# Attention over cached keys: another route for the 32x32 key blocks, and two more weight pieces on GpSimd

## The chip, the cores and the metric

The kernel runs on 1 core of one Trainium2 chip. The metric is device time of one execution in microseconds (us); the median over three runs before the change is 1196.74 us (1196.16 to 1200.01). A core has TensorE (matmul), VectorE, ScalarE, GpSimd and SyncE, each with its own instruction stream; they are ordered by semaphores alone. SyncE here only issues DMAs.

## The reference

The input x has 8 batches of 128 tokens with 512 features, all in float32. Two parts are added to it one after the other:

- Part 1 is a low-rank product per batch, chosen by an adapter number: x = x + (x B^T) A^T.
- Part 2 is attention: x = x + (softmax(q k^T / sqrt(128) + mask) v) Wo. There are 32 query heads and 8 key heads of 128 features, so 8 groups of four query heads. q and k are projections of x with RMS norm and rotary embedding. The keys and values of a batch are 512 rows of a paged cache (16 pages of 32 rows, named by a table), of which those below the batch's length count, and the 128 new rows.

## The kernel before

A float32 matmul is done as three matmuls on float32r pieces: each operand is split into a high part (rounded by ScalarE as it copies) and a low part (raw minus high, done by VectorE or GpSimd), and high x high, high x low and low x high are added up in PSUM.

The work is 64 steps: 8 groups of heads, and in each the 8 batches. Step s has group s // 8, batch s % 8 and slot s % 2 of the double buffers. One loop, `bodies`, runs i from -2 to 64, and in body i each engine does parts of several steps in an order written out by hand: `before` = i - 1 (output projection, accumulation into `acc`), i (weighing the values), `after` = i + 1 (scores and softmax), `ahead` = i + 2 (projections, norm, rotation, keys), `fetched` = i + 3 (gather of cached keys and values).

What the change touches, in the order of one step's keys:

- GpSimd's `gather` (L920) fetches 128 rows x 4 KB of the cache into `kv_raw[slot]` by an indirect DMA (L929). It stands in each body behind `split_values` (L938), which writes `v_hi` (L943) and `v_lo` (L945) and waits until TensorE has weighed the values of the step before.
- SyncE's `move_blocks` (L284) then issues 16 DMAs of 16 KB (L293), one for each 32x32 place, which bring the blocks of the 128x512 keys into the transposed order, in the one buffer `key_blocks` (the space of `lora_bt`). They wait for the gather and, as the buffer is single, for the transpose of the step before.
- VectorE's `turn_blocks` (L691) transposes within the 32x32 blocks (L696), into `key_turned` (the space of `lora_at`). It is early in each body, ahead of `lo_probs` 0 and 1 (L708, L711), which write `pt_lo`, for which TensorE's `weigh_values` (L408, its matmuls are on L324 to L326) waits.
- ScalarE's `split_keys` and GpSimd's `lo_keys` (L950) split the turned keys into `kt_hi` and `kt_lo`.

A group's weights are split in ten pieces: 0 and 1 for k and v, 2 to 5 for q, 6 to 9 for the output projection. ScalarE makes the high part of each, and `lo_weights` (L254, L258) the low part on VectorE or GpSimd. `POOL_PIECES` (L95) names GpSimd's. Pieces 0 to 4 of the next group are made in the body of a group's batch 5, piece 5 in that of batch 6, piece 6 of the group itself at batch 0, and pieces 7 to 9 at batch 1. The raw weights of a group come by two loads of SyncE, 1.5 MB behind batch 1's moves (L307) and 1 MB behind batch 6's (L310). A body of batch b holds the accumulation of the step before it at its end, and the keys' transpose for two steps ahead at its start.

Of the kernel before, what the change touches and what calls it, by code (L numbers as in the profile page):

```python
# [16 lines left out]
F32 = mybir.dt.float32  # L17
# [6 lines left out]
P = 128  # L24
# [4 lines left out]
CH = HID // P  # L29
TOK = NB * P  # L30
PAGES, PSIZE, NPP = 64, 32, 16
L = NPP * PSIZE
KT = L // P
NK = L + P
HALF = NK // 2
ADAPTERS, RANK = 8, 16
RUNS = PSIZE // KT
STEPS = HK * NB
QW = REP * P
KVW = 2 * P  # L40
# [51 lines left out]


KV_PIECES, IN_PIECES, PIECES = CH // 2, CH // 2 + CH, CH // 2 + CH + REP
POOL_PIECES = (2, 4, 9)  # L95


def pool_share(pieces):
# [8 lines left out]
def program(nc, consts, meta, norm_w, x_t, lora_b, lora_a, w_qkv, w_o, kv, out):  # L107
    ctx = ExitStack()
    with ctx:
        def sb(name, shape, dt=F32):  # L110
            return ctx.enter_context(nc.sbuf_tensor(name, shape, dt))
# [4 lines left out]
        def sem(name):  # L116
            return ctx.enter_context(nc.semaphore(name))
# [7 lines left out]
        positions = sb("positions", [P, NB])  # L125
        chosen = sb("chosen", [P, NB])
        lora_bt = sb("lora_bt", [P, CH, P])
        key_blocks = lora_bt[:].rearrange("p c n -> p (c n)")
        lora_at = sb("lora_at", [P, HID])
        down = sb("down", [P, TOK])  # L130
        xt_hi = sb("xt_hi", [P, CH, TOK], F32R)
# [12 lines left out]
        from_run = sb("from_run", [P, KT - 1])  # L144
        head_row = sb("head_row", [P, 1])
        rows_now = sb("rows_now", [P, 2], I32)
        kv_raw = sb("kv_raw", [P, 2, KT + 1, KVW])
        key_turned = lora_at
        kt_hi = sb("kt_hi", [P, NK], F32R)
        kt_lo = sb("kt_lo", [P, NK], F32R)  # L150
        v_hi = sb("v_hi", [P, 2, KT + 1, P], F32R)
# [71 lines left out]
        kq_lo, p_lo, o_lo, acc_done = sem("kq_lo"), sem("p_lo"), sem("o_lo"), sem("acc_done")  # L223
        masked, bias_ready, inv_ready = sem("masked"), sem("bias_ready"), sem("inv_ready")

        blocks_moved, blocks_turned, keys_hi, keys_lo = (
            sem("blocks_moved"), sem("blocks_turned"), sem("keys_hi"), sem("keys_lo"))
        v_hi_ready = sem("v_hi_ready")
        v_split, k_summed, k_ready, q_ready, p_scaled = (
            sem("v_split"), sem("k_summed"), sem("k_ready"), sem("q_ready"), sem("p_scaled"))  # L230
# [3 lines left out]
        def gather_count(s):  # L234

            return 16 * (s.at // 2 + 1)
# [17 lines left out]
        def lo_weights(engine, split, group, piece):  # L254

            engine.wait_ge(w_hi_ready, group * PIECES + (piece + 1))
            raw, hi, lo = weight_piece(piece)
            engine.tensor_tensor(lo, raw, hi.bitcast(F32), ALU.subtract).then_inc(split, 1)  # L258
# [7 lines left out]
        @block.sync  # L266
        def _(sp):
            sp.dma_start(meta_i[:], meta).then_inc(meta_loaded, 16)
            sp.dma_start(const[:, C_FREQ:C_ALL], consts[:, C_FREQ:C_ALL]).then_inc(columns_loaded, 16)
            sp.dma_start(lora_bt[:], lora_b).then_inc(lora_b_loaded, 16)  # L270
            half = TOK // 2
            for c in range(0, CH, 2):
                sp.dma_start(xt[:, c:c + 2, 0:half], x_t[:, c:c + 2, 0:half]).then_inc(x_loaded[c // 2], 16)
            sp.dma_start(lora_at[:], lora_a).then_inc(lora_a_loaded, 16)
            sp.dma_start(norms[:], norm_w).then_inc(norm_loaded, 16)

            w_first = w_qkv[0].rearrange("p (c n) -> p c n", c=CH)
            w_in = w_raw[:].rearrange("p (c n) -> p c n", c=CH)
            sp.dma_start(w_in[:, :, QW:WQKV], w_first[:, :, QW:WQKV]).then_inc(kv_w_loaded, 16)
            sp.dma_start(const[:, 0:C_FREQ], consts[:, 0:C_FREQ]).then_inc(const_loaded, 16)  # L280
            sp.dma_start(xt[:, :, half:TOK], x_t[:, :, half:TOK]).then_inc(x_loaded[2], 16)
            sp.dma_start(w_in[:, :, 0:QW], w_first[:, :, 0:QW]).then_inc(w_loaded, 16)

            def move_blocks(s):  # L284

                sp.wait_ge(gathered[s.slot], gather_count(s))
                if s.at == 0:
                    sp.wait_ge(down_done, 2)
                else:
                    sp.wait_ge(blocks_turned, s.count(1, 0))  # L290
                for j in range(P // 32):
                    for a in range(P // 32):
                        sp.dma_start(key_blocks[32 * j:32 * j + 32, :].rearrange("p (q a c) -> p q a c", q=KT, a=P // 32)[:, :, a, :],  # L293
                                     kv_raw[32 * a:32 * a + 32, s.slot, 0:KT, 32 * j:32 * j + 32]).then_inc(blocks_moved, 16)

            move_blocks(Step(0))

            def body(i):
                fetched = i + 3
                if i.at == -1:  # L300
                    wait_weights(sp, 0, IN_PIECES)
                    sp.dma_start(w_raw[:, 0:REP * HID], w_o[0]).then_inc(w_loaded, 16)
                if fetched.real:
                    move_blocks(fetched)
                if i.real and i.batch == 1 and i.group + 1 < HK:
                    wait_weights(sp, i.group, PIECES)
                    sp.dma_start(w_raw[:], w_qkv[i.group + 1]).then_inc(w_loaded, 16)  # L307
                if i.real and i.batch == NB - 2 and i.group + 1 < HK:
                    wait_weights(sp, i.group + 1, IN_PIECES)
                    sp.dma_start(w_raw[:, 0:REP * HID], w_o[i.group + 1]).then_inc(w_loaded, 16)  # L310

            bodies(body)
            for b in range(NB):

                sp.wait_ge(acc_done, STEPS - NB + b + 1)
                sp.dma_start(out[b], acc[:, b, :]).then_inc(out_stored, 16)
            sp.wait_ge(out_stored, NB * 16)
# [341 lines left out]
        def _(dve):  # L659
# [30 lines left out]

            def turn_blocks(s):  # L691

                dve.wait_ge(blocks_moved, s.count(256, 256))
                if s.at:
                    dve.wait_ge(keys_lo, s.count(1, 0))
                nc.vector.transpose(key_turned[:], key_blocks).then_inc(blocks_turned, 1)  # L696

            def lo_new_key(s):
                dve.wait_ge(kq_hi, s.count(2, 1))
# [133 lines left out]
            def body(i):  # L833
# [32 lines left out]
                    invert_sum(after, 1)  # L866
                if in_used:
                    lo_weights(nc.vector, w_lo_dve, i.group + 1, 0)
                if out_used_before:
                    lo_weights(nc.vector, w_lo_dve, i.group, 8)  # L870
                if i.at == -2:
                    mask_keys(range(0, NB // 2))
                if i.real:
# [27 lines left out]
                if ahead.real:  # L901
                    lo_new_key(ahead)
                    lo_queries(ahead)
                if in_used:
                    lo_weights(nc.vector, w_lo_dve, i.group + 1, 3)
                if out_used:
                    lo_weights(nc.vector, w_lo_dve, i.group, 6)
                if i.real:
# [10 lines left out]
        def _(pool):  # L919
            def gather(s):  # L920

                pool.wait_ge(blocks_moved, (s - 2).count(256, 256))
                pool.wait_ge(v_split, (s - 2).count(1, 1))
                if s.batch == 0:
                    pool.wait_ge(head_row_ready, s.at // NB)
# [87 lines left out]
            def body(i):  # L1013
# [7 lines left out]
                if i.at == -2:  # L1021
                    rope_tables(1, 2, k_rope_ready)

                    for piece in POOL_PIECES[:2]:
                        lo_weights(nc.gpsimd, w_lo_pool, 0, piece)
                    rope_tables(0, 0, rope_ready)
                if ahead.real:
# [11 lines left out]
                if after.real:  # L1039
                    scale_probs(after, 1)  # L1040
                if out_used_before:
                    lo_weights(nc.gpsimd, w_lo_pool, i.group, 9)
                if ahead.real:
                    sum_q(ahead)
# [5 lines left out]
                if ahead.real:  # L1050
                    lo_keys(ahead)
                if in_used:
                    lo_weights(nc.gpsimd, w_lo_pool, i.group + 1, 4)
                if i.at == -1:
                    lo_weights(nc.gpsimd, w_lo_pool, 0, 9)

            bodies(body)
# [41 lines left out]
```

## Time and profile before

| | us |
|---|---|
| median of three runs | 1196.74 |
| the profiled execution's own time | 1197.25 |
| its span, from first to last instruction | 1195.4 |
| TensorE busy in matmuls | 1116.4 |
| VectorE busy | 924.3 |
| ScalarE busy | 756.0 |
| GpSimd busy | 724.0 |

The profile follows one execution. An engine's idle time is put down to what ended it ("<-"). Engines are named PE (TensorE matmul), PEld (its weight loads), DVE (VectorE), ACT (ScalarE), POOL (GpSimd) and SPq (SyncE's queue). A matmul's end is modelled. Idle time of an engine that is not the bottleneck costs nothing in itself. A chain of waits goes back from the last instruction to whatever released each one.

### The profile page before, as it was taken

Reading aid. Unit: us, or ns where it says so; the run is one execution under the profiler, and the core shown is the slowest. Engines: PE = TensorE matmul, PEld = TensorE weight load, DVE = VectorE, ACT = ScalarE, POOL = GpSimd, SP = SyncE. Lnnn points to the kernel's source line nnn. Section 1 sums busy time; section 2 is a strip of 40 time slices with the busy share of each in tenths; the row PEclk is TensorE's granted clock in tenths of the full one; section 3 lists DMA queues with packets and bytes.
Section 4 is the critical chain, followed back from the end, with each engine's and each line's share of the span. In section 5 each row is a group of like instructions: output and inputs, shape, how many; then the busy total and the mean of one; then the engine's idle time right before and its main releaser. Section 6 shows DMA issues by size and latency. Waiting matters only on the chain.

```text
span 1195.4 us, 21138 instructions
## 1 busy us (share of the span) xinstructions
PE 1116.4 (93%) x6464; PEld 969.5 (81%) x6464; DVE 924.3 (77%) x2680; ACT 756.0 (63%) x2144; POOL 724.0 (61%) x829
## 2 busy tenths in 40 slices
PE   5779999999999999999999999999999999999997
PEld 2568887888888888888888888888888888888886
DVE  8777788778868778787877778787787877878774
ACT  3365576666656567666757657666676756766663
POOL 7564665665755666565665657565565646756651
PEclk9899999999999999999999999999999999999999
DMA  5213212232122321331221321323123231132120
GB/s 199 66 34 101 51 36 84 50 89 51 48 72 51 103 46 39 85 101 39 50 84 37 102 50 36 86 50 104 36 50 85 43 96 48 36 86 50 37 70 27
DMA packets 163089, 77.96 MB, mean 65 GB/s; under 512 B 149280, under 2 KB 149920, under 8 KB 161056
## 3 DMA queue, kind: packets, MB, share of 16 engines
q1 hardware_dynamic: 153760, 43.05, 15.6%
q0 software_dynamic: 9216, 33.56, 8.8%
q8 instruction: 52, 0.85, 0.3%
q14 instruction: 61, 0.50, 0.1%
HBM read 57.67 MB, written 2.10 MB: 50 GB/s over the span
## 4 chain that ended last, share of the span: by engine, by line
PE 18%; SPq 13%; DMA 10%; issue 3%; POOL 3%; DVE 3%; ACT 1%; POOLq 0%; ACTq 0%
SPq L293 13%; DMA kv_raw<-kv,rows_now 7%; DMA lora_bt<-kv_raw 3%; PE proj_ps L324 3%; PE score_ps L390 3%; PE proj_ps L326 3%; PE proj_ps L325 3%; PE turn_ps L404 2%; PE o_ps L324 2%; PE o_ps L326 2%; PE o_ps L325 1%; POOL v_lo L945 1%; DVE pt_lo L711 1%; POOL v_hi L943 1%; ACT probs L549 1%
## 5 line engine op out<-in xcount | busy, mean ns | idle before, releaser
L972 POOL TENSOR_SCALAR probs<-probs,row_inv 128x640 f32<-128x640 f32 x256 | 207.2, 811 | 299.4 <-DVE row_inv L733 299.2
L549 ACT ACTIVATE probs<-probs,row_bias,inv_rms 128x640 f32<-128x640 f32 x256 | 234.9, 918 | 138.0 <-DVE row_bias L728 137.6
L544 ACT ACTIVATE pt_hi<-turn_ps 128x512 fp32r<-128x512 f32 x320 | 188.4, 590 | 157.1 <-PE turn_ps L404 157.1
L711 DVE TENSOR_TENSOR pt_lo<-turn_ps,pt_hi 128x512 fp32r<-128x512 f32 x320 | 213.0, 679 | 24.7 <-ACT pt_hi L544 22.4
L721 DVE CUSTOM_DVE_ANT_0 probs<-score_ps,mask 128x640 f32<-128x640 f32 x256 | 208.7, 815 | 8.0 <-PE score_ps L390 1.1
L324 PE MATMUL proj_ps<-wqkv_hi,xt_hi 128*128 128x256 f32 (+1 forms) x512 | 181.7, 355 | 7.1 <-DVE xt_lo L825 7.1
L404 PE MATMUL turn_ps<-const,probs 128*128 128x128 f32 x1280 | 182.7, 274 | 1.4 <-POOL probs L972 1.2
L324 PE MATMUL o_ps<-pt_hi,v_hi 128*128 128x512 f32 x320 | 135.6, 424 | 49.6 <-DVE pt_lo L711 49.2
L326 PE MATMUL proj_ps<-wqkv_hi,xt_lo 128*128 128x256 f32 (+1 forms) x512 | 175.2, 342 | 0.0
L325 PE MATMUL proj_ps<-wqkv_lo,xt_hi 128*128 128x256 f32 (+1 forms) x512 | 174.3, 340 | 0.0
L404 PEld LDWEIGHTS turn_ps<-const,probs 128*128 128x128 f32 x1280 | 154.0, 141 | 20.4 <-POOL probs L972 1.4
L390 PE MATMUL score_ps<-kt_hi,qt_hi 128*128 128x320 f32 x512 | 127.2, 330 | 3.0 <-DVE qt_lo L705 3.0
L326 PE MATMUL o_ps<-pt_hi,v_lo 128*128 128x512 f32 x320 | 126.5, 395 | 0.0
L325 PE MATMUL o_ps<-pt_lo,v_hi 128*128 128x512 f32 x320 | 126.1, 394 | 0.0
L967 POOL TENSOR_TENSOR q_cos<-q_cos,q_sin 128x512 f32<-128x512 f32 x64 | 83.0, 1297 | 61.7 <-DVE q_sin L667 61.7
L390 PE MATMUL score_ps<-kt_hi,qt_lo 128*128 128x320 f32 x512 | 117.1, 310 | 0.0
L390 PE MATMUL score_ps<-kt_lo,qt_hi 128*128 128x320 f32 x512 | 116.6, 309 | 0.0
L324 PEld LDWEIGHTS o_ps<-pt_hi,v_hi 128*128 128x128 f32 x320 | 60.2, 188 | 66.8 <-issue 58.4
L324 PEld LDWEIGHTS proj_ps<-wqkv_hi,xt_hi 128*128 128x128 f32 x512 | 98.5, 192 | 18.7 <-DVE xt_lo L825 7.9
L325 PEld LDWEIGHTS proj_ps<-wqkv_lo,xt_hi 128*128 128x128 f32 x512 | 98.8, 193 | 11.8 <-issue 0.2
L324 PE MATMUL proj_ps<-wo_hi,ot_hi 128*128 128x512 f32 x256 | 106.5, 416 | 1.4 <-DVE ot_lo L716 1.4
L326 PEld LDWEIGHTS proj_ps<-wqkv_hi,xt_lo 128*128 128x128 f32 x512 | 98.2, 192 | 11.6
(107 smaller groups left out, 2382.9 us busy)
## 6 DMA issues: line engine op xcount, KB each, us to landing
lora_bt<-kv_raw SPq DMA_DIRECT2D x1024, 16.0 KB
w_raw<-w_qkv SPq DMA_DIRECT2D x7, 1536.0 KB, 6.8
w_raw<-w_o SPq DMA_DIRECT2D x8, 1024.0 KB, 5.1
out<-acc SPq DMA_DIRECT2D x8, 256.0 KB, 2.2
probs<-x_t SPq DMA_DIRECT2D x2, 512.0 KB, 4.9
probs<-x_t SPq DMA_DIRECT2D x1, 1024.0 KB, 10.6
w_raw<-w_qkv SPq DMA_DIRECT2D x1, 1024.0 KB, 13.7
kv_raw<-kv,rows_now POOLq DMA_INDIRECT x64, 4.5
```

The source lines that it names most:

```text
L293: sp.dma_start(key_blocks[32 * j:32 * j + 32, :].rearrange("p (q a c) -> p q a c", q=KT, a=P // 32)[:, :, a, :], kv_raw[32 * a:32 * a + 32 ...
L324: nc.tensor.matmul(ps_out, w_hi, m_hi, start=first, stop=False)
L325: nc.tensor.matmul(ps_out, w_hi, m_lo, start=False, stop=False)
L326: return nc.tensor.matmul(ps_out, w_lo, m_hi, start=False, stop=last)
L390: last = nc.tensor.matmul(score_ps[:, h % 2, half, 0:HALF], q[:, head], k[:, half * HALF:(half + 1) * HALF], start=(n == 0), stop=(n == 2))
L404: last = nc.tensor.transpose(turn_ps[:, k % 2, h * P:(h + 1) * P], probs[:, s.slot, h, k * P:(k + 1) * P], ident)
L544: nc.scalar.activation(pt_hi[:, (s.at + k) % 2, :], turn_ps[:, k % 2, :], ACT.Copy).then_inc(p_hi, 1)
L549: nc.scalar.activation(row, row, ACT.Exp, bias=row_bias[:, s.slot, h:h + 1], scale=inv_rms[:, s.slot, h:h + 1], accum_out=row_sum[:, s.slo ...
L711: nc.vector.tensor_tensor(pt_lo[:, slot, :], turn_ps[:, k % 2, :], pt_hi[:, slot, :].bitcast(F32), ALU.subtract).then_inc(p_lo, 1)
L721: nc.vector.tensor_tensor_reduce(probs[:, s.slot, h, :].rearrange("p (a n) -> p a n", a=2), score_ps[:, h % 2, :, 0:HALF], mask[:, s.batch ...
L967: nc.gpsimd.tensor_tensor(q_cos[:], q_cos[:], q_sin[:], ALU.add).then_inc(q_ready, 1)
L972: nc.gpsimd.tensor_scalar(row, row, row_inv[:, s.slot, h:h + 1], 1.0, ALU.mult, ALU.mult).then_inc(p_scaled, 1)
```

## The change

The blocks of a step's keys go out to a DRAM scratch `key_rows[slot]` with one store (256 KB, 512 B runs) and come back with four loads (64 KB each, 512 runs of 128 B, one load for each 32 of the key's features). There are two buffers for them, `lora_bt` and the first half of `down`, so loads wait for the transpose of two steps before and for their own store. The gather waits for the store of two steps before rather than for the moves. `POOL_PIECES` grows by 3 and 8: GpSimd makes them behind `lo_keys` at batch 5 and ahead of q's sum at batch 1 (in the first group, in bodies -2 and -1), and VectorE does them no more.

```diff
-POOL_PIECES = (2, 4, 9)
+POOL_PIECES = (2, 3, 4, 8, 9)
...
+        key_rows = nc.dram_tensor("key_rows", (2, P, KT * P), F32, kind="Internal").ap()
         key_turned = lora_at
+        key_blocks = [lora_bt[:].rearrange("p c n -> p (c n)"), down[:, 0:L]]
...
-            def move_blocks(s):
+            def store_keys(s):
                 sp.wait_ge(gathered[s.slot], gather_count(s))
+                if (s - 2).real:
+                    sp.wait_ge(keys_loaded[s.slot], 64 * (s.at // 2))
+                sp.dma_start(key_rows[s.slot].rearrange("p (q n) -> p q n", q=KT),
+                             kv_raw[:, s.slot, 0:KT, 0:P]).then_inc(keys_stored, 16)
+
+            def load_keys(s):
                 if s.at == 0:
                     sp.wait_ge(down_done, 2)
+                elif s.at == 1:
+                    sp.wait_ge(up_done, 2 * CH)
                 else:
-                    sp.wait_ge(blocks_turned, s.count(1, 0))
-                for j in range(P // 32):
-                    for a in range(P // 32):
-                        sp.dma_start(key_blocks[32 * j:32 * j + 32, :].rearrange("p (q a c) -> p q a c", q=KT, a=P // 32)[:, :, a, :],
-                                     kv_raw[32 * a:32 * a + 32, s.slot, 0:KT, 32 * j:32 * j + 32]).then_inc(blocks_moved, 16)
+                    sp.wait_ge(blocks_turned, (s - 2).count(1, 1))
+                sp.wait_ge(keys_stored, s.count(16, 16))
+                rows = key_rows[s.slot].rearrange("(a x) (q n) -> x q a n", x=BLOCK, q=KT)
+                for j in range(P // BLOCK):
+                    part = slice(j * BLOCK, (j + 1) * BLOCK)
+                    sp.dma_start(key_blocks[s.slot][part, :].rearrange("x (q a c) -> x q a c", q=KT, c=BLOCK),
+                                 rows[:, :, :, part]).then_inc(keys_loaded[s.slot], 16)
...
                 if fetched.real:
-                    move_blocks(fetched)
+                    store_keys(fetched)
+                    load_keys(fetched)
...
             def turn_blocks(s):
-                dve.wait_ge(blocks_moved, s.count(256, 256))
+                dve.wait_ge(keys_loaded[s.slot], 64 * (s.at // 2 + 1))
                 if s.at:
                     dve.wait_ge(keys_lo, s.count(1, 0))
-                nc.vector.transpose(key_turned[:], key_blocks).then_inc(blocks_turned, 1)
+                nc.vector.transpose(key_turned[:], key_blocks[s.slot]).then_inc(blocks_turned, 1)
...
             def gather(s):
-                pool.wait_ge(blocks_moved, (s - 2).count(256, 256))
+                pool.wait_ge(keys_stored, (s - 2).count(16, 16))
```

On VectorE the calls `lo_weights(..., i.group, 8)` at batch 1 and `lo_weights(..., i.group + 1, 3)` at batch 5 go. On GpSimd:

```diff
                 if out_used_before:
+                    lo_weights(nc.gpsimd, w_lo_pool, i.group, 8)
                     lo_weights(nc.gpsimd, w_lo_pool, i.group, 9)
                 if ahead.real:
                     sum_q(ahead)
...
                 if ahead.real:
                     lo_keys(ahead)
                 if in_used:
+                    lo_weights(nc.gpsimd, w_lo_pool, i.group + 1, 3)
                     lo_weights(nc.gpsimd, w_lo_pool, i.group + 1, 4)
                 if i.at == -1:
+                    lo_weights(nc.gpsimd, w_lo_pool, 0, 8)
                     lo_weights(nc.gpsimd, w_lo_pool, 0, 9)
```

## Rows read from the trace of the kernel before

**Rows 1.** Busy time by stretch: length, engines' busy us, granted clock, DMA share, GB/s.

```profile
104.26:1162.14 1057.88, 1016.71 (x6002) 893.60 (x6001) 827.84 (x2450) 695.87 (x1990) 653.82 (x748) 1.00 0.25 63
```

**Rows 2.** Waits, whole span: who, for whom, total us, times, longest.

```profile
DVE lora_at L696 <- DMA lora_bt<-kv_raw: 59.6, 47, 3.3
PE o_ps L324 <- DVE pt_lo L711: 49.2, 44, 2.7
```

**Rows 3.** Timeline of a late step: start, duration, instruction, idle before it and releaser.

```profile
633.67 0.69 DVE L737 TENSOR_TENSOR acc<-proj_ps,acc 128x512 f32<-128x512 f32 x1 [0.75 <-PE proj_ps L326]
638.96 1.03 POOL L929 DMA_INDIRECT kv_raw<-kv,rows_now  x1 [0.38 <-POOL rows_now L926]
639.01 0.71 DVE L696 STREAM_TRANSPOSE lora_at<-lora_bt 128x512 f32<-128x512 f32 x1 [1.43 <-DMA lora_bt<-kv_raw]
640.45 0.47 PE L324 MATMUL o_ps<-pt_hi,v_hi 128*128 128x512 f32 x1 [0.82 <-DVE pt_lo L711]
651.44 0.69 DVE L737 TENSOR_TENSOR acc<-proj_ps,acc 128x512 f32<-128x512 f32 x1 [0.74 <-PE proj_ps L326]
```

**Rows 4.** Timeline of a step whose blocks are in time.

```profile
705.30 0.69 DVE L737 TENSOR_TENSOR acc<-proj_ps,acc 128x512 f32<-128x512 f32 x1 [0.73 <-PE proj_ps L326]
...
709.13 0.70 DVE L696 STREAM_TRANSPOSE lora_at<-lora_bt 128x512 f32<-128x512 f32 x1
...
722.02 0.69 DVE L737 TENSOR_TENSOR acc<-proj_ps,acc 128x512 f32<-128x512 f32 x1 [0.75 <-PE proj_ps L326]
```

**Rows 5.** Chain of waits, 636 to 660: start, us, what.

```profile
638.96 4.33 DMA kv_raw<-kv,rows_now
...
654.22 1.84 DMA lora_bt<-kv_raw
```

**Rows 6.** Issue ns of L316, L279, L282; us to landing of L316, L273, L929.

```profile
L316 SPq DMA_DIRECT2D out<-acc x8: 332/382/588, 1148.5 to 1193.0; - x8
DMA to landing us min/median/max: 2.0/2.2/3.2
...
L279 SPq DMA_DIRECT2D w_raw<-w_qkv x1: 688/688/688, 4.1 to 4.1; - x1
...
L282 SPq DMA_DIRECT2D w_raw<-w_qkv x1: 970/970/970, 6.2 to 6.2; - x1
...
DMA to landing us min/median/max: 3.8/4.9/6.0
...
DMA to landing us min/median/max: 4.2/4.5/7.7
```

**Rows 7.** Busy time while only blocks move.

```profile
645.00:653.00 8.00, 8.00 (x48) 6.96 (x47) 6.63 (x21) 6.41 (x20) 4.67 (x5) 1.00 0.16 25
```

**Rows 8.** Timeline of GpSimd at a batch 1.

```profile
805.03 1.29 POOL L258 TENSOR_TENSOR wo_lo<-w_raw,wo_hi 128x512 fp32r<-128x512 f32 x1
...
809.20 0.80 POOL L972 TENSOR_SCALAR probs<-probs,row_inv 128x640 f32<-128x640 f32 x1 [1.62 <-DVE row_inv L733]
```

**Rows 9.** Timeline from batch 5 into batch 6, of two groups.

```profile
597.66 0.69 DVE L737 TENSOR_TENSOR acc<-proj_ps,acc 128x512 f32<-128x512 f32 x1
599.88 1.75 POOL L258 TENSOR_TENSOR wqkv_lo<-w_raw,wqkv_hi 128x512 fp32r<-128x512 f32 x1
602.41 1.56 POOL L945 TENSOR_TENSOR v_lo<-kv_raw,v_hi 128x640 fp32r<-128x640 f32 x1
603.01 1.51 DVE L258 TENSOR_TENSOR wqkv_lo<-w_raw,wqkv_hi 128x512 fp32r<-128x512 f32 x1
605.26 0.47 PE L324 MATMUL o_ps<-pt_hi,v_hi 128*128 128x512 f32 x1 [1.77 <-DVE pt_lo L711]
...
1027.56 0.79 DVE L258 TENSOR_TENSOR wqkv_lo<-w_raw,wqkv_hi 128x512 fp32r<-128x512 f32 x1
1029.09 0.47 PE L324 MATMUL o_ps<-pt_hi,v_hi 128*128 128x512 f32 x1 [0.17 <-DVE pt_lo L711]
```

**Rows 10.** Timeline of TensorE ahead of the first accumulation.

```profile
91.67 0.47 PE L324 MATMUL o_ps<-pt_hi,v_hi 128*128 128x512 f32 x1 [2.66 <-DVE pt_lo L711]
```

More of the change, by code:

```diff
@@ L37 @@
 RUNS = PSIZE // KT
+BLOCK = 32
 STEPS = HK * NB
@@ L127, in program @@
         lora_bt = sb("lora_bt", [P, CH, P])
-        key_blocks = lora_bt[:].rearrange("p c n -> p (c n)")
         lora_at = sb("lora_at", [P, HID])
@@ L224, in program @@
         masked, bias_ready, inv_ready = sem("masked"), sem("bias_ready"), sem("inv_ready")
-        blocks_moved, blocks_turned, keys_hi, keys_lo = (
-            sem("blocks_moved"), sem("blocks_turned"), sem("keys_hi"), sem("keys_lo"))
+        keys_stored, keys_loaded = sem("keys_stored"), [sem("keys_loaded0"), sem("keys_loaded1")]
+        blocks_turned, keys_hi, keys_lo = sem("blocks_turned"), sem("keys_hi"), sem("keys_lo")
         v_hi_ready = sem("v_hi_ready")
@@ L282, in _ @@
             sp.dma_start(w_in[:, :, 0:QW], w_first[:, :, 0:QW]).then_inc(w_loaded, 16)
-            def move_blocks(s):
+            def store_keys(s):
                 sp.wait_ge(gathered[s.slot], gather_count(s))
+                if (s - 2).real:
[3 more added lines that the diff above has]
+            def load_keys(s):
                 if s.at == 0:
                     sp.wait_ge(down_done, 2)
-                else:
-                    sp.wait_ge(blocks_turned, s.count(1, 0))
-                for j in range(P // 32):
-                    for a in range(P // 32):
-                        sp.dma_start(key_blocks[32 * j:32 * j + 32, :].rearrange("p (q a c) -> p q a c", q=KT, a=P // 32)[:, :, a, :],
-                                     kv_raw[32 * a:32 * a + 32, s.slot, 0:KT, 32 * j:32 * j + 32]).then_inc(blocks_moved, 16)
-            move_blocks(Step(0))
+                elif s.at == 1:
+                    sp.wait_ge(up_done, 2 * CH)
+                else:
+                    sp.wait_ge(blocks_turned, (s - 2).count(1, 1))
[5 more added lines that the diff above has]
+                                 rows[:, :, :, part]).then_inc(keys_loaded[s.slot], 16)
+            store_keys(Step(0))
+            load_keys(Step(0))
             def body(i):
@@ L868, in body @@
                     lo_weights(nc.vector, w_lo_dve, i.group + 1, 0)
-                if out_used_before:
-                    lo_weights(nc.vector, w_lo_dve, i.group, 8)
                 if i.at == -2:
@@ L903, in body @@
                     lo_queries(ahead)
-                if in_used:
-                    lo_weights(nc.vector, w_lo_dve, i.group + 1, 3)
                 if out_used:
@@ L1022, in body @@
                     rope_tables(1, 2, k_rope_ready)
-                    for piece in POOL_PIECES[:2]:
+                    for piece in POOL_PIECES[:3]:
                         lo_weights(nc.gpsimd, w_lo_pool, 0, piece)
```

## The prediction, on record before the changed kernel ran

> **What bounds the kernel now.** First the busy time by stretch [rows 1]: between the 1st and the 61st accumulation into acc (60 steps, 1057.88 us) TensorE is busy 1016.71 us and every other engine far less; its granted clock is 1.00, the 2.4 GHz level. A step takes 17.63 us on average and TensorE idles for 0.69 us of it. So TensorE's work sets the end, and a gain must come out of its idle time. Second, the waits [rows 2]: TensorE's largest is weigh_values waiting for pt_lo (49.2 us, 44 times), and VectorE's largest is the 32x32 transpose waiting for the moved key blocks (59.6 us, 47 times). Third, the timeline of one step ties them together [rows 3]. The step runs from the accumulation at 633.67 to the next at 651.44, 17.77 us. VectorE stands 1.43 us until the blocks are there, transposes them (0.71), and only then makes pt_lo, for which TensorE stood 0.82 us. In a step in which the blocks are in time [rows 4] the same work takes 722.02 - 705.30 = 16.72 us, and VectorE comes to its transpose 709.13 - 705.30 = 3.83 us after the accumulation. So 1.43 - 0.82 = 0.61 us of lateness are free, and each stall costs its length and 17.77 - 16.72 - 0.82 = 0.23 us more.
>
> Why the blocks are late is read from the chain [rows 3, 5]. The gather starts 5.29 us after the accumulation, lands 4.33 us later, at 643.29, and the last of 16 small DMAs, issued one behind the other by SyncE, lands at 656.06. I call this stretch from gather landed to blocks landed X: 12.77 us. Blocks are ready 5.29 + 4.33 + 12.77 = 22.39 us after the accumulation; they are wanted one period and 3.83 us after it. With a free period they are 22.39 - 16.72 - 3.83 = 1.84 us late, which stretches that step by 1.84 - 0.61 + 0.23 = 1.46 us, and so the next step's blocks are nearly in time again. Half of the steps are free and half stalled, and 0.73 us a step is near the 0.91 that the mean shows; the rest comes from steps with weight loads. **The threshold: with X below 12.77 - 1.84 + 0.61 = 11.54 us no step stalls on keys.**
>
> **Keys' path, the new X.** Removed: 16 issues, 643.29 to 654.22, and 1.84 us until the last has landed [rows 5]. Added: one store and four loads, in series.
> Store: the trace has a 256 KB SBUF-to-HBM store, out<-acc: 0.38 us to issue, 2.0 to 3.2 us to land, median 2.2 [rows 6]. I take 2.2, and 0.1 for SyncE's wake-up.
> Load issues: each has 512 runs of 128 B. A load of 512 runs of 1 KB took 0.69 us to issue (L279), the slowest 0.97 (L282), the store 0.38 [rows 6]. That the issue grows with the runs (four times the small ones) is against the first. I take 0.69; three of them lie ahead of the last load.
> Last load to landing: the small DMAs needed 1.84 us after some 0.6 of issue [rows 5], so 2.4 at least; the loads of x, of 512 KB, 3.8 to 6.0 while others were in flight [rows 6]. I take 3.2.
> X = 2.2 + 0.1 + 3 x 0.69 + 3.2 = 7.6 us; low end 2.0 + 3 x 0.38 + 2.4 = 5.5; high end 3.2 + 3 x 0.97 + 6.0 = 12.1. The middle is 3.9 us inside the threshold.
>
> What the DMA engines do meanwhile: during the moves they were busy 16% at 25 GB/s [rows 7]. 25 GB/s is 195 pieces of 128 B a us, so 0.16 x 16 engines / 195 = 13 ns of engine time a piece. The 2048 pieces of a step are 128 an engine, 1.7 us: they can follow the four issues closely. This price is for SBUF to SBUF; no row has 128 B pieces out of HBM.
> The Trainium skill speaks against the change here ("DMA: Bandwidth & Descriptors", "Why small descriptors are slow (HBM only)"): a fixed cost for each small packet weighs on transfers with HBM and not on those within SBUF. With its 3 cycles beside the 4 that 128 B take, an estimate from that page is 13 x 7/4 = 23 ns and X longer by 1.3 us, 8.9 in all: inside the threshold, so the sum would be the same 1148. No run here shows it yet.
>
> **Order of the loads.** Loads of a step now wait for the transpose of two steps before, done long ago, as a second buffer (down) is free after the start; the gather waits for the store and not for the moves. Both fall out of the chain. Behind the load waits on SyncE stand only the weight loads and the next store: SyncE is through at 5.3 + 4.3 + 2.3 + 4 x 0.7 = 14.7 us of a step. The weight load at batches 1 and 6 so starts some 5 us earlier than now, ahead of the next gather (at 16.7 + 5.3 = 22). Now the two meet: gathers then land in up to 7.7 us against 4.5 [rows 6].
>
> **Weight pieces.** VectorE loses 16 pieces, which were mostly beside its waits for TensorE: taken as nothing, except at the start (below). GpSimd gains them.
> At batch 1, piece 8 (as piece 9, 1.29 us [rows 8]) delays the rest; after q's sum GpSimd stood 1.62 us for row_inv [rows 8], which covers it. Without that cover 7 x 1.3 = 9 us.
> At batch 5, piece 3 stands ahead of the value split and the gather: about 1.3 us later. The blocks have 11.54 - 7.6 = 3.9 us to spare, so nothing; but VectorE's piece 5 follows its transpose there. In the trace this piece took 1.51 us where GpSimd's v_lo had begun before it, and TensorE stood 1.77 us; where it began before v_lo it took 0.79 and TensorE stood 0.17 [rows 9]. After the change GpSimd does 3 and 4 from 599.88 on. At 1.30 each (a piece's time in rows 8; the 1.75 of rows 9 overlapped VectorE's piece 3, which goes) it is through at 602.48, 4.8 us after the accumulation at 597.66. Piece 5 wants to start at 3.83 + 0.7 = 4.5, so it waits some 0.3 us. I put 0.5 + 0.23 = 0.7 us on each of 7 steps, between 0.25 and 2.0.
> The Trainium skill ("SBUF — State Buffer", "Who interferes with whom") has this as a lock: a VectorE operation with two inputs in SBUF and a GpSimd one that reads SBUF exclude each other, and the later one stands until the first ends. The trace agrees in 0.79 against 1.51 us. By the rule it is the start times that count, so a piece 3 and 4 that slip by a second put the whole 1.8 us stall back, 7 x 1.3 = 9 us: that is in the third rival.
>
> **Sum.** 60 steps at 16.72 are 1003.2. Steps without a key stall still took 0.26 more at batch 1 (7 steps), 0.23 at batch 5 (8) and 0.1 at batch 7 (7), by the 61 accumulations: 4.4. Batch 6: 7 x 0.7 = 4.9. Together 1012.5 against 1057.88: 45.4 off. Ahead of the first accumulation TensorE's stall of 2.66 us at 91.67 [rows 10] is the same cause (2.9 with its restart); one piece less on VectorE before the first weighing, 0.8. The last three steps move no keys: nothing. In all 49.1 off the profiled execution's 1197.25 (span 1195.4): 1148.2. The median of the runs is 0.5 below that execution, so 1147.7, say **1148 us**.
>
> **Rivals.**
> 1. Keys still late in part: loads land near the long end. At X = 12.1, 1.17 us late, a stall of 0.8 in every second step: 61 x 0.4 = 24 us back, 1172. For it: the HBM pieces are unmeasured, and the gather at batch 5 comes later. Against: 16% DMA share.
> 2. No change: X comes out near 12.8, so 1197 less the start's small gain.
> 3. GpSimd becomes late at the group boundaries: 14 places by about 1.3 to 1.8 us, some 21 us back: 1169. For it: two pieces in a row ahead of v_hi. Against: its 1.62 us of idle time, and that it waits for TensorE elsewhere.
> 4. Slower: pieces out of HBM cost so much that the loads take longer than 16 issues. With c us a piece and 128 an engine, X = 2.3 + 0.7 + 128 c + 1.8; it reaches the threshold at c = 53 ns and today's X at 62 ns. At 70 ns X is 13.8: 2.8 us late, a stall of 2.4 in every second step, so 1.2 a step against today's 0.73, 60 x 0.5 = 30 us more, or 1227. For it: no row has such pieces out of HBM. Against: five times the 13 ns would be needed. The Trainium skill's rule on small packets, named above, points this way, and to rival 1.
> 5. That the four loads are issued as slowly as 16 (2.4 us each) would give X = 2.3 + 3 x 2.4 + 4.2 = 13.7 and rival 4's time; the 0.69 row excludes nearly all of it.
>
> **Chances.** Forecast (1142 to 1156) 0.68; rival 1 0.12; rival 3 0.09; rival 2 0.03; rivals 4 and 5 0.08. A change under 0.3%, 3.6 us, can't be told from none. Faster 0.89, same 0.03, slower 0.08. The range is 1142 (the 9.3 us of extras gone, less what the start may lose) to 1172, the ends of rivals 1 and 3.
>
> **What would show it.** X in the chain at 6 to 9 us; no wait of VectorE's transpose for the loads over 0.6 us; TensorE's wait for pt_lo under 10 us in total, nearly all at batch 6; accumulations 16.7 us apart; gathers in 4.5 us after weight loads. The forecast is wrong if the loads' landing is over 5 us each, if the transpose still waits in most steps, or if TensorE waits in a new place, as for q_cos or p_scaled, at batch 1.

## The result, and the profile after

The changed kernel takes **1141.39 us** (median of four runs, 1140.82 to 1143.06); the kernel before took 1197.64 beside it (1196.16 to 1200.01). The ratio is 0.9531, with its 95% interval 0.9511 to 0.9551: 4.5 to 4.9% faster. The forecast was 1148 us in a range of 1142 to 1172, so the time lies 0.6 us below the low end; two later sets of runs of the same kernel gave 1142.42 and 1142.0. The direction came as forecast, and so did the mechanism in the main. What failed were terms of the sum: the extra time at batches 5, 6 and 7, which was put too high, and the gain at the start, which was put too low.

Busy time by stretch of the kernel after. Columns: start:end and length in us, then busy us and instructions of PE, PEld, DVE, ACT and POOL, the granted clock, the DMA engines' share, GB/s. The first line is the 60 steady steps; it answers to [rows 1].

```profile
98.34:1106.27 1007.93, 1006.76 (x6002) 890.70 (x6001) 818.98 (x2436) 697.88 (x1990) 667.48 (x762) 1.00 0.31 82
```

TensorE's idle time in the 60 steps fell from 1057.88 - 1016.71 = 41.17 us to 1007.93 - 1006.76 = 1.17, which is 40.0 us. The same 6002 matmuls were also busy for 9.95 us less. So TensorE had not only stood in its stalls: its matmuls had also run slower for a while behind some of them.

The waits of the kernel after that answer to [rows 2] (who, for whom, total us, times, longest):

```profile
DVE lora_at L711 <- DMA down<-key_rows: 2.7, 2, 2.2
...
PE o_ps L339 <- DVE pt_lo L726: 5.2, 6, 1.6
```

VectorE's 47 waits for keys (59.6 us) are two, and TensorE's 44 waits for pt_lo (49.2 us) are six, none of them in the 60 steps: three lie ahead of the first accumulation and three in the last steps. Of the two key waits, 2.17 us are at the start and 0.57 in one step of a batch 7.

The timeline of a step of the kernel after, to be laid beside [rows 3] and [rows 4] (start, duration, instruction, idle time before it and what ended it):

```profile
720.15 0.69 DVE L752 TENSOR_TENSOR acc<-proj_ps,acc 128x512 f32<-128x512 f32 x1 [0.75 <-PE proj_ps L341]
...
723.98 0.70 DVE L711 STREAM_TRANSPOSE lora_at<-down 128x512 f32<-128x512 f32 x1
725.45 1.03 POOL L940 DMA_INDIRECT kv_raw<-kv,rows_now  x1 [0.37 <-POOL rows_now L937]
...
725.94 0.39 PE L339 MATMUL o_ps<-pt_hi,v_hi 128*128 128x512 f32 x1
...
729.59 0.55 SPq L291 DMA_DIRECT2D key_rows<-kv_raw  x1
732.25 2.60 SPq L306 DMA_DIRECT2D lora_bt<-key_rows  x4
...
736.87 0.69 DVE L752 TENSOR_TENSOR acc<-proj_ps,acc 128x512 f32<-128x512 f32 x1 [0.75 <-PE proj_ps L341]
```

The step is 736.87 - 720.15 = 16.72 us, the period of a step in time. VectorE reaches its transpose 3.83 us after the accumulation and doesn't wait. The gather starts 5.30 us after it, as before. TensorE begins to weigh the values at 725.94, 10.93 us before the next accumulation. The gather's data land at 729.58, the store is issued at 729.59, and the four loads from 732.25 to 734.85, 14.7 us after the accumulation.

The DMAs' own rows (issue ns least/median/most; then us from issue to landing, likewise), the store first:

```profile
L291 SPq DMA_DIRECT2D key_rows<-kv_raw x64: 553/554/637, 16.3 to 1082.6; - x64
DMA to landing us min/median/max: 2.6/2.6/4.2
...
L306 SPq DMA_DIRECT2D lora_bt<-key_rows x128: 561/630/1887, 20.6 to 1070.4; - x128
DMA to landing us min/median/max: 2.2/2.5/3.8
```

X is now 2.6 for the store, some 2.0 to the last of four issues, and 2.5 until that one lands: 7.2 us with the wake-ups between them. Step by step it is 7.0 to 8.5 us, median 7.3, against the 12.77 that the prediction read.

**Where the 55.8 us came from.** The profiled executions are 1197.25 and 1141.41 us. The 60 steps gave 1057.88 - 1007.93 = 49.95. The way to the first accumulation gave 104.26 - 98.34 = 5.92. What follows the 61st accumulation is the same within 0.1 us (33.26 and 33.33).

### The profile page after: what moved, and what is told of

Its sections match the earlier page's. It is cut to its first block, busy times and chain, and to the rows that moved or that the text cites. A ratio compares the mean times of both kernels' runs of the same rounds, so it can differ in the third digit from the quotient of the medians.

```text
span 1139.6 us, 20496 instructions
## 1 busy us (share of the span) xinstructions
PE 1103.6 (97%) x6464; PEld 964.2 (85%) x6464; DVE 912.2 (80%) x2664; ACT 758.0 (67%) x2144; POOL 739.8 (65%) x845
## 4 chain that ended last, share of the span: by engine, by line
PE 93%; DVE 2%; ACT 1%; DMA 1%; issue 1%; POOL 0%; SPq 0%; POOLq 0%; DVEq 0%; ACTq 0%
PE score_ps L405 19%; PE proj_ps L339 13%; PE proj_ps L341 13%; PE proj_ps L340 13%; PE turn_ps L419 12%; PE o_ps L339 7%; PE o_ps L341 6%; PE o_ps L340 6%; PE turn_ps L394 2%; PE score_ps L385 1%; PE turn_ps L462 0%; DMA kv_raw<-kv,rows_now 0%; PE score_ps L451 0%; DVE pt_lo L726 0%; DMA key_rows<-kv_raw 0%
## 5 line engine op out<-in xcount | busy, mean ns | idle before, releaser
L726 DVE TENSOR_TENSOR pt_lo<-turn_ps,pt_hi 128x512 fp32r<-128x512 f32 x320 | 216.6, 682 | 36.3 <-ACT pt_hi L559 31.9
L339 PE MATMUL o_ps<-pt_hi,v_hi 128*128 128x512 f32 x320 | 132.9, 415 | 6.4 <-DVE pt_lo L726 5.2
L341 PEld LDWEIGHTS proj_ps<-wqkv_hi,xt_lo 128*128 128x128 f32 x512 | 97.1, 190 | 11.5
L956 POOL TENSOR_TENSOR v_lo<-kv_raw,v_hi 128x640 fp32r<-128x640 f32 x64 | 100.2, 1565 | 5.3
```

Source lines behind the costliest of these rows:

```text
L339: nc.tensor.matmul(ps_out, w_hi, m_hi, start=first, stop=False)
L341: return nc.tensor.matmul(ps_out, w_lo, m_hi, start=False, stop=last)
L726: nc.vector.tensor_tensor(pt_lo[:, slot, :], turn_ps[:, k % 2, :], pt_hi[:, slot, :].bitcast(F32), ALU.subtract).then_inc(p_lo, 1)
L956: nc.gpsimd.tensor_tensor(v_lo[:, s.slot, :, :], raw, v_hi[:, s.slot, :, :].bitcast(F32), ALU.subtract).then_inc(v_split, 1)
```

## The experiments

The theory is that the time is set by the chain from one gather to the blocks, with its threshold. The rivals are given with each expectation. Ratios are against runs of the kernel before on the same chip (medians 1198.6 to 1202.1); the changed kernel, run again beside the last experiments, gave 1142.42 and 1142.0 us.

### Which part of the change it was

**Keys alone.** The changed kernel, with pieces 3 and 8 back on VectorE:

```diff
-POOL_PIECES = (2, 3, 4, 8, 9)
+POOL_PIECES = (2, 4, 9)
...
+                if out_used_before:
+                    lo_weights(nc.vector, w_lo_dve, i.group, 8)
```

(and so for piece 3, with GpSimd's calls gone).

> Keys over HBM with one store and four loads as in the changed kernel, but GpSimd makes pieces 2, 4 and 9 as before (3 and 8 are VectorE's again). Theory (keys in time carry all of the steady gain, the pieces only a part of the start): steps of 16.72 us, of 16.97 at batches 1 and 6, so about 1 us better than the changed kernel in the steady stretch; at the start TensorE's stall near 72 us is back (2.6 against 0.9) with a fall of the granted clock behind it, 3 us worse. About 1143 us. Rival (the 6.8 us that my sum missed were brought by the pieces): 1148 us or more.

Measured: 1142.38 us, 0.9538 (0.9499 to 0.9576). The keys' route brings the whole gain. The 60 steps of this kernel:

```profile
100.88:1107.63 1006.75, 1006.36 (x6002) 890.76 (x6001) 826.01 (x2450) 697.85 (x1990) 654.05 (x748) 1.00 0.31 82
```

The steady part is 1.2 us shorter than with the pieces moved, and the first accumulation comes later, at 100.88 against 98.34, 98.57 and 99.76 in three profiled executions of the changed kernel. So the pieces' move costs about 1.2 us at the group boundaries and gives 1.1 to 2.5 at the start; in the time of the whole kernel the runs show no difference.

**Pieces alone.** The kernel before, with `POOL_PIECES = (2, 3, 4, 8, 9)` and the calls moved as in the change.

> Only the pieces: 16 small moves as before, GpSimd makes 2, 3, 4, 8 and 9. Theory: VectorE's transpose still waits for the moves in 40 to 50 steps, about 60 us in all; the stall near 72 us shrinks and its clock fall goes, 3 us gained: 1194 us (1190 to 1198). Rival (pieces bring 7 us): 1190 us or less.

Measured: 1210.07 us, 1.0118 (1.0066 to 1.0169): slower, where 1194 was expected. Timeline of this kernel around a batch 6 and 7:

```profile
176.84 0.69 DVE L737 TENSOR_TENSOR acc<-proj_ps,acc 128x512 f32<-128x512 f32 x1
185.06 1.04 POOL L925 DMA_INDIRECT kv_raw<-kv,rows_now  x1 [0.36 <-POOL rows_now L922]
...
202.16 0.71 DVE L696 STREAM_TRANSPOSE lora_at<-lora_bt 128x512 f32<-128x512 f32 x1 [3.69 <-DMA lora_bt<-kv_raw]
203.60 0.77 PE L324 MATMUL o_ps<-pt_hi,v_hi 128*128 128x512 f32 x1 [3.08 <-DVE pt_lo L711]
...
217.39 0.69 DVE L737 TENSOR_TENSOR acc<-proj_ps,acc 128x512 f32<-128x512 f32 x1 [0.73 <-PE proj_ps L326]
```

Behind piece 3 the gather starts 8.22 us after the accumulation, not 7.3 as at this place before. Without slack in the chain that lateness goes straight into the next step: VectorE waits 3.69 us and TensorE 3.08. In the stretch behind that stall the granted clock is lower:

```profile
203.60:217.39 13.79, 13.79 (x59) 11.51 (x60) 9.08 (x31) 7.64 (x22) 4.64 (x6) 0.78 0.27 80
```

From this matmul to the accumulation a step in time takes 10.93 us (725.94 to 736.87 above); here it is 13.79, at a granted clock of 0.78 of the 2.4 GHz level, so in part at 1.2 GHz. The whole step takes 22.83 us: longer by the stall's 3.08 and again by 3.0.

Of the 12 us some 8 are in the 60 steps (1065.98 us against 1057.88). The other 3.9 are at the start, where 3 had been expected as a gain. There the transpose waits 8.25 us for its keys and TensorE stands for 7.65:

```profile
94.39 0.76 PE L324 MATMUL o_ps<-pt_hi,v_hi 128*128 128x512 f32 x1 [7.65 <-DVE pt_lo L711]
```

The two edits aren't additive: the pieces are nearly free only where the keys have slack.

**Two buffers alone.** The old 16 moves, but into two buffers, waiting for the transpose of two steps before (each buffer counts its own moves, and the gather waits for those of its slot):

```diff
-                    sp.wait_ge(blocks_turned, s.count(1, 0))
+                    sp.wait_ge(blocks_turned, (s - 2).count(1, 1))
...
-                        sp.dma_start(key_blocks[32 * j:32 * j + 32, :]...
+                        sp.dma_start(key_blocks[s.slot][32 * j:32 * j + 32, :]...
```

> The kernel before with one thing of the change: two buffers for the blocks, so the 16 moves within SBUF no longer wait for the transpose of the step before, and the gather waits for the moves of its own slot. Theory: the moves start when the gather lands, which is later than that transpose, so nothing changes: 1197 us (1193 to 1200), with the transpose waiting some 60 us in all. Rival (the decoupling is a good part of the gain): under 1180 us.

Measured: 1198.78 us, 1.0009 (0.9985 to 1.0034). Its waits for keys (the two buffers are two rows) come to 58.7 us against 59.6:

```profile
DVE lora_at L698 <- DMA down<-kv_raw: 40.6, 27, 3.2
DVE lora_at L698 <- DMA lora_bt<-kv_raw: 18.1, 16, 2.3
```

The buffer that is free sooner brings nothing by itself. It is the shorter X.

### The price of X, in steps

One to three 256 KB stores of constants to a spare DRAM tensor stand between the keys' store and the loads, each waited for (N is 1, 2 or 3); the rest is as changed.

```diff
                 sp.wait_ge(keys_stored, s.count(16, 16))
+                sp.wait_ge(const_loaded, 16)
+                for n in range(N):
+                    sp.dma_start(spare.rearrange("p (q n) -> p q n", q=KT),
+                                 const[:, 0:KT * P].rearrange("p (q n) -> p q n", q=KT)).then_inc(spare_stored, 16)
+                    sp.wait_ge(spare_stored, 16 * (N * s.at + n + 1))
```

> The changed kernel with one store more of 256 KB (out of the constants, to a DRAM tensor of its own) between each step's store and its loads, waited for: X, from gather landed to blocks landed, grows from 7.2 by about 2.7 to 9.9 us. Theory (threshold of X 11.5 in a plain step, 8.9 behind a batch 6, whose gather starts 3 us later): plain steps stay at 16.72 us; 7 steps at batch 7 stall by about 1 us each, the start by 3 more: 1141 + 11 = 1152 us. Rival (lateness costs its length in each step): 60 x 2.7 = 160 us more.

> Two stores more: X about 12.6, that of the kernel before (12.8). Theory: every second step stalls by about 1.1 us, and we are near the kernel before: 1196 us (1185 to 1205). Rival (moving within SBUF or the single buffer cost something beside X): clearly under the kernel before, 1170 us or less.

> Three stores more: X about 15.3. Theory: 4.1 us late in every second step, a stall of 3.8 us, 1.9 a step: 1141 + 115 + start = 1260 us, if the granted clock stays. Second theory (a stall of 2.5 us or more is followed by a stretch at the lower clock, as behind the stalls near 72 and 92 us of the kernel before, worth some 1.5 us): about 30 such stalls add 45 us, 1305 us, and the granted clock over the steady stretch falls below 0.97. Rival (no clock part): clock 1.00, 1260 us.

Measured: 1155.39 us (0.9607, 0.9543 to 0.9671), 1205.14 (1.0039, 1.0001 to 1.0078) and 1312.67 (1.0915, 1.0811 to 1.1018). Equal additions to X cost 13, 50 and 108 us.

With one store more X is 9.0 to 11.0 us, median 9.5, and plain steps still take 16.72 us: they had that much slack. The loss is at the batches 7 (17.82 us on average), where X meets a late gather, and at the start (first accumulation at 104.20 us).

With two more the time is that of the kernel before, or up to 0.8% above it, by another route: part of the steps stall again. Chain of waits of this kernel in one such step (start, us, what):

```profile
905.61 6.29 DMA kv_raw<-kv,rows_now
911.92 2.60 DMA key_rows<-kv_raw
914.57 1.99 DMA spare<-const
916.58 3.26 DMA spare<-const
919.85 0.57 SPq L313
920.46 0.64 SPq L313
921.14 0.64 SPq L313
921.82 2.56 DMA lora_bt<-key_rows
```

X is 924.38 - 911.90 = 12.5 us in this step, which is a long one: one of its added stores took 3.26 us to land. From step 5 on X is 11.1 to 14.1 us in this kernel, median 11.5; in the 46 late steps of the kernel before it is 11.5 to 13.1, median 11.9. So the chain is about as long as before, though through HBM and with other DMAs, and the time is about that of before: it is set by the length of this chain, not by the kind of DMA in it.

With three more, X is 13.1 to 17.7 us, median 13.8, and about every second step has a stall, 1.6 to 3.9 us long in most and 4.3 to 7.6 at batch 7. Timeline and stretch behind one of them:

```profile
446.89 0.47 PE L346 MATMUL o_ps<-pt_hi,v_hi 128*128 128x512 f32 x1 [2.43 <-DVE pt_lo L733]
```

```profile
446.89:459.49 12.60, 12.60 (x59) 10.61 (x60) 9.08 (x31) 7.63 (x22) 4.68 (x6) 0.86 0.33 111
```

The stretch is 12.60 - 10.93 = 1.67 us longer than in a step in time, at a granted clock of 0.86. The 60 steps of this kernel:

```profile
108.67:1281.39 1172.72, 1062.78 (x6002) 930.58 (x6001) 821.38 (x2436) 697.55 (x1990) 664.16 (x762) 0.94 0.37 110
```

TensorE is idle for 109.9 us of them, and its matmuls are busy for 56.0 us more than in the changed kernel. This execution took 1316.49 us, so with the idle time alone it would be near 1260; the rest is mostly the clock, 0.94 over these steps. The expectation had put the idle time alone at 1260 too, but from an X of 15.3 us: that the two agree is partly chance.

**Sixteen loads out of HBM** in place of four, each of 128 pieces (the counts waited for grow from 64 to 256):

```diff
-                    sp.dma_start(key_blocks[s.slot][part, :].rearrange("x (q a c) -> x q a c", q=KT, c=BLOCK),
-                                 rows[:, :, :, part]).then_inc(keys_loaded[s.slot], 16)
+                    for a in range(P // BLOCK):
+                        sp.dma_start(key_blocks[s.slot][part, :].rearrange("x (q a c) -> x q a c", q=KT, c=BLOCK)[:, :, a, :],
+                                     rows[:, :, a, part]).then_inc(keys_loaded[s.slot], 16)
```

> The changed kernel with 16 loads of 128 pieces in place of four of 512: the same bytes, pieces and route over HBM, only the number of issues is that of before. Theory (X is issues in a row): X = 2.7 + 16 x 0.64 + 1.9 = 14.9 us, 3.7 us late in every second step: 1240 to 1300 us, slower than the kernel before. Rival (the gain is the route, as blocks moved within SBUF are slow): it keeps most of the gain, under 1170 us.

Measured: 1364.42 us, 1.1345 (1.1269 to 1.1421). In one step the chain has X = 743.54 + 2.16 - 730.77 = 14.9 us, as expected, but the time is above the range given (1240 to 1300). Issues stretch now and then (one took 1.77 us), and stalls of 2.8 to 7.0 us come with a lower clock (0.919 over the span). While only these loads run:

```profile
734.00:743.00 9.00, 9.00 (x60) 8.14 (x59) 6.26 (x21) 7.75 (x19) 5.73 (x7) 1.00 0.15 24
```

The DMA engines are 15% busy at 24 GB/s, as in [rows 7] within SBUF (16%, 25 GB/s). Either route is held by SyncE's issues, 0.64 us apart. In the kernel after, with four loads of 512 pieces, the same pieces come three times as fast:

```profile
733.00:736.00 3.00, 3.00 (x19) 2.59 (x18) 2.67 (x13) 2.95 (x8) 0.65 (x2) 1.00 0.50 78
```

So the gain is in the count of issues in series: with the same bytes by the same route the two kernels are 223 us apart, the lower clock included.

### What was left at batches 6 and 1

**pt_lo ahead of VectorE's pieces 5 and 7**, so that TensorE should never stand for it; and the same with the first group's pieces 8 and 9 on GpSimd put behind the gather of body 0:

```diff
+                if i.real:
+                    lo_probs(i, 0)
+                    lo_probs(i, 1)
                 if in_used_before:
                     lo_weights(nc.vector, w_lo_dve, i.group + 1, 5)
                 if out_used_before:
                     lo_weights(nc.vector, w_lo_dve, i.group, 7)
-                if i.real:
-                    lo_probs(i, 0)
-                    lo_probs(i, 1)
```

> The changed kernel once more, as the measure for the two beside it: 1141.4 us (1140 to 1143).

> The changed kernel with VectorE's pieces 5 (batch 6) and 7 (batch 1) behind pt_lo 0 and 1 rather than ahead of them. Theory (the 0.33 us more at batch 6 and 0.29 at batch 1 are pt_lo behind that piece): 14 steps fall to 16.72 us, 4.3 us in all: 1137 us. Rival (they are something else, or the piece is late for q's projection or the output projection there): 1141 us or more.

> The same, and in the first group GpSimd makes pieces 8 and 9 behind the gather of body 0 rather than ahead of the value split before it. Theory: that gather starts some 2 us earlier, the transpose's last key wait (2.17 us near 84 us) and TensorE's stall of 1.56 us go: 1135 us. Rival (the gather there waits for something else, or the first output projection waits for the pieces): no better than the kernel without it.

Measured: 1147.12 us (0.9556, 0.9534 to 0.9579) and 1146.3 (0.9546, 0.9525 to 0.9568): 4.7 and 3.9 us slower than the changed kernel beside them (1142.42). Timeline of the first at a batch 6:

```profile
441.55 1.57 POOL L956 TENSOR_TENSOR v_lo<-kv_raw,v_hi 128x640 fp32r<-128x640 f32 x1
441.98 1.69 DVE L260 TENSOR_TENSOR wqkv_lo<-w_raw,wqkv_hi 128x512 fp32r<-128x512 f32 x1
443.77 0.47 PE L339 MATMUL proj_ps<-wqkv_hi,xt_hi 128*128 128x512 f32 x1 [0.68 <-issue]
```

Piece 5 now comes 0.43 us behind the start of GpSimd's v_lo and takes 1.69 us, not 0.8 to 0.9, and the next group's q projection waits. The cure put it on the wrong side of v_lo, and a batch 6 takes 17.61 us where it took 17.05. Batch 1 got longer too, 17.23 us where it took 17.0: there the output projection now waits for GpSimd's pieces, seven times, 0.27 us each.

```profile
501.21 0.47 PE L339 MATMUL proj_ps<-wo_hi,ot_hi 128*128 128x512 f32 x1 [0.26 <-POOL wo_lo L260]
```

In the second kernel VectorE's last wait for keys at the start is gone, as expected. But TensorE's stalls there only moved (1.38 and 1.13 us in place of 0.85, 0.16 and 1.78), and the first accumulation came at 98.47 against 98.75: no gain there that these runs can tell.

**Only batch 1.** Piece 7 behind pt_lo 0 and 1, piece 5 left where it was, and GpSimd's piece 8 behind its `sum_k`:

```diff
-                if out_used_before:
-                    lo_weights(nc.vector, w_lo_dve, i.group, 7)
                 if i.real:
                     lo_probs(i, 0)
                     lo_probs(i, 1)
+                if out_used_before:
+                    lo_weights(nc.vector, w_lo_dve, i.group, 7)
```

> The changed kernel with two moves at batch 1 alone: VectorE's piece 7 behind pt_lo 0 and 1, and GpSimd's piece 8 ahead of its first scaling of probs, where it idles for 2 us, so that piece 9 is no longer late for the output projection. Theory: the 7 steps at batch 1 fall from 17.01 to 16.72 us, 2.0 us in all: 1140 us. Rival (piece 8 there holds up the scaling of probs or the key's scale, on which scores or turns wait): batch 1 stays at 17.0 or more, 1142 us.

> The changed kernel again, beside the next one: 1141 to 1143 us.

Measured: 1139.55 us (1139.01 to 1141.79), 0.9492 (0.947 to 0.9514), beside 1142.0 for the changed kernel. Batch 1 takes 16.81 us in place of 17.01, seven times. Its 60 steps:

```profile
100.02:1106.66 1006.64, 1005.79 (x6002) 890.87 (x6001) 819.52 (x2435) 696.86 (x1990) 665.34 (x762) 1.00 0.31 82
```

These are 1.3 us below the changed kernel's, as 7 x 0.2 = 1.4 asks. The medians are 2.4 us apart; what the rest is the trace doesn't show, as the profiled execution was the slowest of the five. It is the fastest version here, though its interval overlaps that of the changed kernel run beside it (0.9496 to 0.954). Piece 7 behind pt_lo alone had made batch 1 longer (17.23), so the gain came with the move of GpSimd's piece 8.

## Why the prediction was right, and where not

Two terms of the sum failed: the extras at the group boundaries (9.3 us forecast, 4.7 measured) and the start (3.7 forecast, 5.9 measured). Together they are the 6.8 us between the sum of 1148.2 and the profiled 1141.4.

**The bound and the threshold: right, but read from a slow step.** X below 11.54 us was to end the key stalls. At a median of 7.3 they ended, with one store more plain steps had none, and with two more (median 11.5) they were back, with about the time of before. But 12.77 us was a long X. In the step that was read, the last of the 16 issues began 10.93 us behind the gather's landing (643.29 to 654.22); the median of all steps is 9.66, and with 1.84 to land that makes X 11.5, just at the threshold. So a plain step of before was not always late by 1.84 us: it was late when its issues stretched or its gather, 4.2 to 7.0 us, landed late. The sum didn't use this figure, so the forecast wasn't hurt by it; the X of rival 2 and the 62 ns of rival 4 did use it. That half of the steps were free while the other half paid was seen with three stores more: plain even batches took 16.72 us (one 17.31), odd ones 20.8 to 21.3 on average and those of batch 7 26.2.

**The new X: right, by errors that cancel in part.** 7.6 was forecast, 7.3 measured (median). The store took 2.6, not 2.2; an issue 0.63, not 0.69; the last landing 2.5, not 3.2.

**HBM's price for a piece.** In the stretch 733 to 736 the DMA engines moved 78 GB/s at a share of 0.50, which is 0.50 x 16 / 78 GB/s x 128 B = 13 ns of engine time a piece, as within SBUF. With that, issues of 0.63 us and X at 7.3, rivals 1, 2, 4 and 5 fell together. The estimate worked out from the Trainium skill ("DMA: Bandwidth & Descriptors", "Why small descriptors are slow (HBM only)") was 23 ns a piece; these loads took 13, and the measurement decides.

**The period of 16.72 us: right.** The batches 0, 2, 3 and 4 took 16.72 on average in all groups.

**The extras at the group boundaries: mis-sized, 9.3 forecast and 4.7 measured.** Batch 1 was right (0.26 forecast, 0.29 measured, 7 times). Batch 5 was put at 0.23 and took 0.02; batch 7 at 0.1 and took 0.03. I had read these from the shortest such steps of before, as steps "without a key stall". In them TensorE showed no idle time, but VectorE had waited 0.47 and 0.48 us for keys, inside the free lateness of 0.61, and they were 0.23 and 0.11 us longer all the same:

```profile
585.10 0.71 DVE L696 STREAM_TRANSPOSE lora_at<-lora_bt 128x512 f32<-128x512 f32 x1 [0.47 <-DMA lora_bt<-kv_raw]
903.41 0.71 DVE L696 STREAM_TRANSPOSE lora_at<-lora_bt 128x512 f32<-128x512 f32 x1 [0.48 <-DMA lora_bt<-kv_raw]
```

No idle time shown did not mean no delay.

Batch 6 was put at 0.7 and took 0.33. Its timeline, to be laid beside [rows 9]:

```profile
434.04 0.69 DVE L752 TENSOR_TENSOR acc<-proj_ps,acc 128x512 f32<-128x512 f32 x1
436.24 2.56 POOL L260 TENSOR_TENSOR wqkv_lo<-w_raw,wqkv_hi 128x512 fp32r<-128x512 f32 x2
438.48 0.87 DVE L260 TENSOR_TENSOR wqkv_lo<-w_raw,wqkv_hi 128x512 fp32r<-128x512 f32 x1
440.03 1.57 POOL L956 TENSOR_TENSOR v_lo<-kv_raw,v_hi 128x640 fp32r<-128x640 f32 x1
440.10 0.47 PE L339 MATMUL o_ps<-pt_hi,v_hi 128*128 128x512 f32 x1
```

GpSimd is through with pieces 3 and 4 at 438.80, 4.76 us after the accumulation (4.8 forecast). VectorE's piece 5 wants to start at 4.44 and is held 0.2 us or less (0.3 forecast), and TensorE shows no idle time. The order and the times of these operations were right; the 0.5 us that I then put on them had no row behind it. The Trainium skill has this order of starts as a lock ("SBUF — State Buffer", "Who interferes with whom"). The traces agree: 0.87 us where piece 5 began before v_lo, 1.69 where it began behind it. Of the 0.33 us at batch 6 only 0.12 came with the moved piece: with the keys' route alone these steps took 0.21 us more than 16.72, and those of batch 1 0.28.

**The start: mis-sized, 3.7 forecast and 5.92 measured.** Of the 5.92, 1.81 us came ahead of the first weighing, where I had 0.8 for one piece less on VectorE. The stall that was to go entirely [rows 10] didn't: it fell from 2.66 to 1.56, as the gather there stands behind the first group's pieces 8 and 9, and VectorE still waits 2.17 us for its keys. The rest was in the main the clock. Two stretches of the start before the change, between first matmuls of weighing and to the first accumulation:

```profile
72.48:84.01 11.53, 10.83 (x54) 9.04 (x54) 9.14 (x31) 7.28 (x23) 5.99 (x9) 0.87 0.23 57
...
91.67:104.26 12.59, 12.59 (x59) 10.66 (x60) 9.09 (x32) 7.64 (x22) 4.65 (x6) 0.86 0.22 56
```

The same work after:

```profile
70.67:80.77 10.10, 9.60 (x53) 7.90 (x54) 9.21 (x31) 7.27 (x23) 8.36 (x11) 1.00 0.24 75
...
87.35:98.34 10.99, 10.99 (x59) 9.39 (x60) 8.97 (x31) 7.62 (x22) 5.15 (x7) 1.00 0.49 114
```

The granted clock was 0.87 and 0.86 behind stalls of 2.56 and 2.66 us, and 1.00 behind 0.86 and 1.56 us. In the second stretch, without idle time in either kernel, that is 12.59 - 10.99 = 1.60 us. The first stretch gained 1.43 us: 0.20 of idle time, and 10.83 - 9.60 = 1.23 of busy time for the same matmuls, the clock again. My sum priced a stall by its length and a restart of 0.23. For these two that was too little, and it outweighs that the stall didn't go entirely.

How much the start gains is partly chance. In a later execution of the changed kernel the last of these stalls was 1.98 us, the granted clock behind it was 0.86, and the first accumulation came at 99.76; in another the stall was 1.70 us, the clock 1.00 and the accumulation at 98.57. Against the one profiled execution of before that is a gain of 4.5 to 5.9 us. The stretch behind the stall of 1.98 us:

```profile
87.20:99.76 12.56, 12.56 (x59) 10.65 (x60) 9.08 (x32) 7.64 (x22) 4.66 (x7) 0.86 0.59 166
```

**The pieces: nothing, but only under cover.** The gather at batch 6 starts 8.35 us after the accumulation, about 1 us later (1.3 forecast), and the 3.9 us of slack take it, as written. Where the text took VectorE's 16 pieces as nothing, that held (1.2 us in 60 steps, the other way). I had not priced the pieces without the keys' slack; that came out at 12 us slower. Rival 3, GpSimd late at the boundaries at 21 us, fell: the steps there took 0.3 us more than plain ones, and 0.2 to 0.3 of it they took without the moved pieces too.

**The range.** Its low end named the right thing, the 9.3 us of extras gone; that alone is 1138.4. I stopped at 1142 for what the start might lose, and the start gained instead. With the extras at 4.7 and the start at 5.9 the sum is 1148.2 - 4.6 - 2.2 = 1141.4.

**The gathers after weight loads** were to land in 4.5 us. The median of all is 4.4. The 7.7 us that the prediction read is the first gather of all, in both kernels; from the sixth gather on the longest were 5.5 to 7.0 us, nearly all of them the two of a group that follow a weight load, and now the longest is 5.4. The one wait of 0.57 us at a batch 7 is left.

## To carry to other kernels

Follow a wait back to the chain that feeds it, write down the lateness from which it costs anything, and count in that chain the issues in series, not the bytes: 4 or 16 loads of the same data were 223 us apart. Work moved to another engine is free only while the chain behind it has slack, so price it with that slack and without (1.2 us in the steps and 12 us in all here). For a step's undisturbed length take one in which no engine on the path waited at all, read a chain from several steps and not from one, and allow behind a long stall for what TensorE's clock may lose.

## What the hardware showed that I had not expected

- SyncE's issue of a load took 0.63 us in the median with 512 pieces of 128 B and 0.60 with 128, so it hardly grew with the pieces here. Single ones took up to 1.89 us; why is open.
- Stores of the same 256 KB, both out of SBUF, landed in 2.0 us (the constants, in the experiments with more stores) and 2.6 us (`kv_raw`), both in the median; why is open too.
- Behind many of TensorE's stalls of 1.8 to 3.1 us the granted clock fell to 0.78 to 0.87 over the next stretch, which cost 1.6 to 3.0 us more, about as much again as the stall. So it was in two steps of the kernel before (20.35 us with a stall of 1.83, 20.75 with 2.22: 1.8 more in each). But not behind all: with two stores more, stalls of 2.26 and 2.35 us made steps of 19.23 and 19.30, which is 0.25 and 0.23 more, the restart alone. Stalls up to 1.68 us there cost no more than that (18.63). So the 2.5 us that the expectation for three stores took as a limit isn't one, and what decides is open.
